# Two layers of cross attention: VectorE's side work is cut into pieces and put off in its order, and GpSimd makes seven of eight low parts where layer 1 runs alone

## What was changed

VectorE's side operations become steps of their own. `put_off` queues them, one is placed per slot of `hook`, no sooner than two slots later, and `drain` places all that are left before a step that needs them or would overtake them. The first cast of a split comes one chunk later, the second three chunks later instead of two outside of the lead; the three-part split of the negated maxima (`neg_parts`) comes one chunk after them; the combining of a unit is cut into 3 (layer 0) or 7 (layer 1) pieces, fuse_exp into 4, fuse_probs into 3 (the first is ScalarE's), the low parts of weights and of x into 2, the end of a value block into 2. The work is otherwise the same, except that the multiplications and the addition of `combine` work on halves. In the tail, GpSimd makes 7 of 8 low parts instead of 5 of 8.

```diff
+    pieces, slot_no = deque(), [0]
+
+    def put_off(*steps):
+
+        for step in steps:
+            pieces.append((slot_no[0] + 2, step))
+
+    def drain():
+        while pieces:
+            o.add(*pieces.popleft()[1])
+
...
         done["splits"] += 1
         o.add("split", u, m, key, i)
 
+        def first():
+            o.add("split_hi", u, m, key, i)
+
+        later.append((now[0] + 1, first))
+
         def lower():
             o.add("lower", u, m, key, i)
             done["part"][i % 2] += 1
             o.note[key[0] + "_split", u, m] = tuple(done["part"])
-        later.append((now[0] + 2, lower))
+        later.append((now[0] + (2 if phase(now[0]) == "lead" else 3), lower))
...
         def w_split():
             o.note["wq_split", u] = done["x_in"]
             o.add("wq_split", u)
+            put_off(*[("wq_split_lo", u, i) for i in range(2)])
...
 
         def q_task(m):
             def go():
+                drain()
                 job = o.open_job("q", u, m)
...
+                    if k == NE - 1:
+                        drain()
                     o.add("v", u, blk, k)
                     if k < NE - 1:
                         yield
+                put_off(("v_hi", u, blk), ("v_rest", u, blk))
...
             return go
 
         def rows_task():
+            if ("neg_parts", g) not in o.nth:
+                settle()
             o.open_job("max_rows", g)
             o.add("max_rows", g)
             rows_done.add(g)
 
         def neg_task():
             o.add("neg", g)
+            later.append((now[0] + 1, lambda: o.add("neg_parts", g)))
...
+            drain()
             o.add("fuse_root", u)
 
-        def fuse_exp():
-            o.add("fuse_exp", u)
-
-        def fuse_probs():
-            o.add("fuse_probs", u)
+        def fuse_exp(i):
+            def go():
+                o.add("fuse_exp", u, i)
+            return go
+
+        def fuse_probs(i):
+            def go():
+                o.add("fuse_probs", u, i)
+            return go
+
+        def idle():
+            pass
+        fusing = [fuse, idle] + [fuse_exp(i) for i in range(4)] + [idle] + [fuse_probs(i) for i in range(3)]
...
             o.add("wo_loads", u)
 
         def w_split():
+            drain()
             o.note["wo_split", u] = done["wo"]
             o.add("wo_split", u)
+            put_off(*[("wo_split_lo", u, i) for i in range(2)])
...
 
         def finish(m):
             def go():
+                drain()
                 job = o.open_job("finish", u, m)
                 for k in range(NM):
                     o.add("finish", u, m, k)
...
     def turn_head(u, h):
+        if h == 0:
+            drain()
         o.open_job("turn_head", u, h)
...
-        o.add("combine", u)
+        put_off(*[("combine", u, i) for i in range(3 if layer == 0 else 7)])
...
             later.popleft()[1]()
         slot_no[0] += 1
+        if pieces and pieces[0][0] <= slot_no[0]:
+            o.add(*pieces.popleft()[1])
         for _ in range(limit):
...
                 score_to(following + 1)
             while values_due:
+                if h == 0 or c == 0 and h == 1:
+                    drain()
                 o.add("values", values_due.popleft(), 1)
             low_to(following)
...
                 o.add("mix", n, 1, k)
                 hook(1 + (len(topq) + len(bgq)) // 8)
             if c == NU - 1:
+                if h == 0:
+                    drain()
                 o.add("values", n, 0)
                 values_due.append(n)
...
 
-    on_pool = [layer_of[n] == 1 and (n < tail or n % 8 in (0, 2, 3, 5, 6)) for n in range(len(chunks))]
+    on_pool = [layer_of[n] == 1 and (n < tail or n % 8 != 4) for n in range(len(chunks))]
...
                     _, u, m, key, i = s
                     w, n = MW[m], SQ if key[0] == "q" else 512
-                    f, h = part_f[0:w, i % 2, 0:n], part_bf[0:w, i % 2, :, 0:n]
+                    f = part_f[0:w, i % 2, 0:n]
                     e.wait_ge(s_bg, job[key] + 1)
                     if i >= 2:
                         e.wait_ge(s_part[i % 2], 48 * (i // 2))
                     e.tensor_copy(f, bank[bank_of[key]][0:w, 0:n]).then_inc(s_free, 1)
+                elif kind == "split_hi":
+                    _, u, m, key, i = s
+                    w, n = MW[m], SQ if key[0] == "q" else 512
                     e.wait_ge(s_free, job[key] + 1)
-                    e.tensor_copy(h[:, 0, :], f).then_inc(s_h0, 1)
+                    e.tensor_copy(part_bf[0:w, i % 2, 0, 0:n], part_f[0:w, i % 2, 0:n]).then_inc(s_h0, 1)
                 elif kind == "lower":
...
                         e.tensor_reduce(neg_max[:, layer, 1, :], mp[:, :, 1:3], AX_X, ALU.max, negate=True).then_inc(s_mx, 1)
-                    i0 = 4 * nth[s]
+                elif kind == "neg_parts":
+                    g = s[1]
+                    layer = UNITS[seq[g][0]][0]
                         e.wait_ge(s_mem, 8)
-                    e.wait_ge(s_mx, i0 + 1)
-                    e.tensor_copy(part[:, 0], value).then_inc(s_mx, 1)
-                    e.wait_ge(s_mx, i0 + 2)
-                    e.tensor_tensor(rest, value, part[:, 0], ALU.subtract).then_inc(s_mx, 1)
-                    e.wait_ge(s_mx, i0 + 3)
-                    e.tensor_copy(part[:, 1], rest).then_inc(s_mx, 1)
-                    e.wait_ge(s_mx, i0 + 4)
...
                     e.tensor_copy(ho[:, :, h, SUM_COL[1] + 1], src[:, :, 2 * DH]).then_inc(s_free, 1)
                 elif kind == "combine":
-                    u = s[1]
+                    _, u, piece = s
                     layer = UNITS[u][0]
                     i0 = comb_base[u]
+                    st = (piece - 1) % ST
+                    half = slice(HEADS * st, HEADS * (st + 1))
                     ho = heads_out[layer][:, :, :, :].rearrange("p s h v -> p (s h) v")
-                    at = attn[:].rearrange("p s h d -> p (s h) d")
+                    at = attn[:].rearrange("p s h d -> p (s h) d")[:, half]
+                    image = ho[:, half, DH:2 * DH] if layer else None
                     rs, rs2 = small[:, layer, :], small[:, 2, :]
-                    if layer == 0:
+                    if piece == 0 and layer == 0:
                         e.wait_ge(s_values, ST * heads0[head_end[u, HEADS - 1] + 1])
+                        e.reciprocal(rs, ho[:, :, SUM_COL[0]]).then_inc(s_comb, 1)
+                        e.tensor_copy(w4.rearrange("p (x n) -> p x n", n=IP), ho[:, :, CTX_COL:CTX_COL + IP]).then_inc(s_comb, 1)
+                    elif piece == 0:
+                        e.wait_ge(s_free, job["turn_head", u, HEADS - 1] + 1)
+                        e.reciprocal(rs, ho[:, :, SUM_COL[1]]).then_inc(s_comb, 1)
+                        e.reciprocal(rs2, ho[:, :, SUM_COL[1] + 1]).then_inc(s_comb, 1)
+                    elif piece <= ST:
+                        e.wait_ge(s_comb, i0 + 1)
+                        e.tensor_tensor(at, ho[:, half, 0:DH], bc(rs[:, half], DH), ALU.mult).then_inc(s_comb, 1)
+                    elif piece <= 2 * ST:
+                        e.wait_ge(s_comb, i0 + 2)
+                        e.tensor_tensor(image, image, bc(rs2[:, half], DH), ALU.mult).then_inc(s_comb, 1)
                     else:
-                        e.wait_ge(s_free, job["turn_head", u, HEADS - 1] + 1)
-                    e.reciprocal(rs, ho[:, :, SUM_COL[layer]]).then_inc(s_comb, 1)
-                    if layer == 0:
-                        e.tensor_copy(w4.rearrange("p (x n) -> p x n", n=IP), ho[:, :, CTX_COL:CTX_COL + IP]).then_inc(s_comb, 1)
-                        e.wait_ge(s_comb, i0 + 1)
-                        e.tensor_tensor(at, ho[:, :, 0:DH], bc(rs, DH), ALU.mult).then_inc(s_comb, 1)
-                    else:
-                        image = ho[:, :, DH:2 * DH]
-                        e.reciprocal(rs2, ho[:, :, SUM_COL[1] + 1]).then_inc(s_comb, 1)
-                        e.wait_ge(s_comb, i0 + 1)
-                        e.tensor_tensor(at, ho[:, :, 0:DH], bc(rs, DH), ALU.mult).then_inc(s_comb, 1)
-                        e.wait_ge(s_comb, i0 + 2)
-                        e.tensor_tensor(image, image, bc(rs2, DH), ALU.mult).then_inc(s_comb, 1)
...
-                elif kind in SPLITS:
-                    name, raw, (hi, lo), nth_of = SPLITS[kind]
-                    for i, (h, f, r) in enumerate(zip(rows_of_chunks(hi.bitcast(F32)), rows_of_chunks(raw), rows_of_chunks(lo))):
-                        e.wait_ge(s_hi[name], 2 * nth_of[s[1]] + i + 1)
-                        e.tensor_tensor(r, f, h, ALU.subtract).then_inc(s_lo[name], 1)
+                elif kind in LOW_SPLITS:
+                    _, u, i = s
+                    name, raw, (hi, lo), nth_of = SPLITS[LOW_SPLITS[kind]]
+                    e.wait_ge(s_hi[name], 2 * nth_of[u] + i + 1)
...
```

More of the change, by code:

```diff
@@ L166, in x_split @@
             o.add("x_split", u)
+            put_off(*[("x_split_lo", u, i) for i in range(2)])
         def q_task(m):
```

(101 more changed lines are left out.)

43 lines of the change are left out of this document (14 added, 29 removed).

## What the kernel has to compute

```python
# layer 0
scores_t = einsum('bhsd,bhtd->bhst', q, k_t) * attn_scale
probs_t = softmax(scores_t)
text_out = einsum('bhst,bhtd->bhsd', probs_t, v_t)
attn_scores = einsum('bhsd,bhnd->bhsn', q, k_ip) * attn_scale
qsem = l2norm(einsum('bhst,bte->bhse', probs_t, text_ehs))
sem = einsum('bhse,bne->bhsn', qsem, l2norm(ip_ehs))
probs_ip = softmax(attn_scores + 0.5 * sem) * spatial_mask[None, None, :, None]
ip_out = einsum('bhsn,bhnd->bhsd', probs_ip, v_ip)
out = (text_out + ip_out) @ W_out + b_out + hidden_states
# layer 1, on the result of layer 0
q = heads(x @ Wq.T); k = heads(text @ Wk.T); v = heads(text @ Wv.T)
out = attend(q, k, v) + attend(q, heads(ip @ Wk_ip.T), heads(ip @ Wv_ip.T))
out = out @ Wo.T + bo + x
```

## The kernel as it stood

| | before |
|---|---|
| measured, median of 3 (us) | 3664.71 (3664.42 to 3669.52) |
| profiled execution, its own time (us) | 3666.47 |
| span of its profile (us) | 3664.7 |
| TensorE matmul busy | 3466.9 us (95%), 24976 instructions |
| VectorE busy | 2224.2 us (61%), 5650 |
| ScalarE busy | 1737.0 us (47%), 3821 |
| GpSimd busy | 1066.1 us (29%), 889 |
| mean granted TensorE clock | 0.977 |
| chain that ended last | PE 83%, DVE 13%, issue 2%, DMA 1%, ACT 1% |

### Its profile

The page is one execution under the profiler, slowest core; times in us unless marked ns, Lnnn a source line. Parts: engine busy times, 40 slices in busy tenths (PEclk is TensorE's granted clock), DMA queues, the critical chain, the costliest instruction groups (busy, mean ns, idle before and its releaser), DMA issues.

```text
span 3664.7 us, 65992 instructions
## 1 busy us (share of the span) xinstructions
PE 3466.9 (95%) x24976; PEld 2943.8 (80%) x24976; DVE 2224.2 (61%) x5650; ACT 1737.0 (47%) x3821; POOL 1066.1 (29%) x889
## 2 busy tenths in 40 slices
PE   6999999999999999999999999999999999999877
PEld 3888878887888787887888887788788898889655
DVE  5444456656565565665656555666666666666787
ACT  1333333544454454454544445445454555555655
POOL 2111000233332322324333332233423322322344
PEclk8999999999999999999999999999999999999878
DMA  5325523324762232243385232232347422222232
GB/s 166 114 69 66 106 79 86 91 67 102 66 118 59 68 78 76 65 108 90 74 83 102 63 84 63 76 106 66 96 68 81 71 49 58 60 55 48 51 81 48
DMA packets 642895, 289.04 MB, mean 79 GB/s; under 512 B 463282, under 2 KB 597634, under 8 KB 642580
## 3 DMA queue, kind: packets, MB, share of 16 engines
q1 hardware_dynamic: 642580, 284.82, 37.1%
HBM read 205.69 MB, written 79.04 MB: 78 GB/s over the span
## 4 chain that ended last, share of the span: by engine, by line
PE 83%; DVE 13%; issue 2%; DMA 1%; ACT 1%; POOL 0%; SPq 0%; POOLq 0%; DVEq 0%; ACTq 0%
PE acc L927 8%; PE acc L934 8%; PE acc L929 8%; PE acc L930 7%; PE acc L935 7%; PE acc L928 7%; PE score L897 4%; PE score L978 3%; PE spare L978 3%; PE score L899 3%; PE av L965 3%; PE av L969 3%; PE score L1016 2%; DVE prob_lo L1195 2%; PE spare L1016 2%
## 5 line engine op out<-in xcount | busy, mean ns | idle before, releaser
L1122 ACT ACTIVATE prob<-score 128x512 f32<-128x512 f32 x1219 | 729.2, 598 | 1626.6 <-PE score L899 1607.3
L1445 POOL TENSOR_TENSOR prob_lo<-prob,prob_hi 128x512 fp32r<-128x512 f32 x593 | 781.2, 1319 | 1587.0 <-ACT prob_hi L1125 1586.7
L927 PE MATMUL acc<-tok_v,prob_hi 128*128 128x300 f32 x2240 | 905.3, 404 | 1.2 <-POOL tok_lo L1474 0.7
L929 PE MATMUL acc<-tok_lo,prob_hi 128*128 128x256 f32 (+1 forms) x2560 | 763.3, 298 | 0.6 <-POOL tok_lo L1474 0.6
L934 PE MATMUL acc<-tok_v,prob_lo 128*128 128x278 f32 (+1 forms) x2560 | 749.9, 293 | 6.5 <-DVE prob_lo L1195 6.4
L1125 ACT ACTIVATE prob_hi<-score 128x512 fp32r<-128x512 f32 x1219 | 725.4, 595 | 0.0
L930 PE MATMUL acc<-tok_lo,prob_hi 128*128 128x256 f32 (+1 forms) x2560 | 722.1, 282 | 0.0
L935 PE MATMUL acc<-tok_v,prob_lo 128*128 128x256 f32 (+1 forms) x2560 | 720.7, 282 | 0.0
L928 PE MATMUL acc<-tok_v,prob_hi 128*128 128x256 f32 x2240 | 630.3, 281 | 0.0
L1195 DVE TENSOR_TENSOR prob_lo<-prob,prob_hi 128x512 fp32r<-128x512 f32 x687 | 510.6, 743 | 85.5 <-ACT prob_hi L1125 85.2
L929 PEld LDWEIGHTS acc<-tok_lo,prob_hi 128*128 128x128 f32 (+1 forms) x2560 | 487.5, 190 | 8.0 <-issue 4.6
(11 more groups left out here) (317 smaller groups left out, 5228.8 us busy)
## 6 DMA issues: line engine op xcount, KB each, us to landing
k_ring<-k_scr SPq DMA_DIRECT2D x160, 384.0 KB
tok_v<-v_scr SPq DMA_DIRECT2D x160, 176.0 KB, 3.3
v_ring<-v_scr SPq DMA_DIRECT2D x160, 148.5 KB, 3.4
ctx_t<-in_ctxT SPq DMA_DIRECT2D x8, 2048.0 KB, 10.6
q_ring<-q_scr SPq DMA_DIRECT2D x160, 96.0 KB
v_scr<-v_stage SPq DMA_DIRECT2D x32, 440.0 KB, 2.6
k_scr<-part_bf SPq DMA_DIRECT2D x32, 384.0 KB, 2.6
v_scr<-v_stage SPq DMA_DIRECT2D x36, 330.0 KB, 9.8
```

Source lines behind the costliest of these rows:

```text
L927: e.matmul(out_a[:, 0:SEG + VCOLS], p_hi, tok_v[0:kk, c, seg, v_lo:v_lo + SEG + VCOLS], start=first, stop=False)
L929: e.matmul(out_a[:, t0:t0 + SEG], p_hi, tok_lo[0:kk, c, seg * SEG:(seg + 1) * SEG], start=False, stop=False)
L1122: e.activation(prob[:, es, :], bank_s[:, :], ACT.Exp, scale=SCALE)
L1445: e.tensor_tensor(prob_lo[:, ps, :], prob[:, es, :], prob_hi.bitcast(F32)[:, ps, :], ALU.subtract).then_inc(s_low[1], 1)
```

## Expected

The prediction took TensorE to bound the kernel and summed 3665 - 30 (waits on VectorE) - 10 (low parts moved to GpSimd in the last 265 us) = 3625 us, between 3590 and 3668 us.

## On the chip

New time over old: 0.9842, so faster.

The changed kernel takes 3608.22 us (median of 4 runs, 3603.99 to 3615.64), beside 3666.91 us for the kernel before on the same chip. The ratio is 0.9842, with a 95% interval of 0.9823 to 0.9861: faster by 1.6%, some 58 us.

A forecast was written before the change was run, and what follows sets the result against it.

The forecast's parts named there:

- the body is bound by TensorE and its waits on VectorE are the thing to win: From 400 to 3400 us: TensorE busy all but 93 of 3000 us; waits on VectorE about 75 us.
- 30 of 75 us: From 400 to 3400 us: of about 75 us that TensorE waits on VectorE, 30 us were expected back.
- bursts and not volume: From 400 to 3400 us: VectorE is only 61% busy, so TensorE waits behind bursts in VectorE's order.
- the 40%: From 400 to 3400 us: expected share of TensorE's 75 us of waits on VectorE to come back, 30 us.
- the two largest waits: From 400 to 3400 us: matmuls of the maxima waiting for VectorE's reductions, 15.9 and 9.9 us in 17 waits.
- the prediction's list of bursts: VectorE's low halves of a weight, two casts of a split, combining and fusing steps, four steps behind each negated maximum.
- moving 33 low parts to GpSimd takes 30 us off VectorE and brings 10 us: Last 265 us: VectorE's 206 us lose 30, GpSimd's 114 us gain 45, TensorE's 18.8 us wait shrinks; 10 us won.
- The way to the slower side: Near the end: 0.5 us for each of 33 low parts, some 4 us more, no gain elsewhere: 3685 us; slower 0.12.

## Afterwards

### Why the prediction was right in its time and main cause, and where a step missed

**The main cause is shown.** TensorE lost time in the woven part (2765 of 3665 us, where the chunks of both layers alternate) because VectorE's side work stood in blocks in its one order: reductions that hand a PSUM bank back waited behind them. With the queue of pieces taken out and all else of the change kept, the kernel took 3670.62 us, against 3608.22 us for the change and 3664 to 3667 us for the kernel before: without the queue nothing of the gain is left. In the woven part the gaps of TensorE went from 87 us to 41 us with the change, and were 83 us with all of it but the queue.

**That the body is bound by TensorE and its waits on VectorE are the thing to win: right.** 46 of the 87 us came back where the prediction counted 30 of 75 us. The 75 us were themselves too low: the waits on VectorE in the view that the prediction read, from 400 to 3400 us, sum to 88 us. VectorE's busy time there moved only from 1705 to 1694 us, so bursts and not volume was the right reading of a VectorE that is 61% busy. The term that was mis-sized is the 40%, a guess at how many waits a piece per slot resolves: the two largest waits fell from 25.8 to 6.0 us, 77% and not 40%.

**The prediction left the clock out: a term of the sum that was missing.** The granted clock was read as 0.99 and taken as nothing to win. The time at half clock in the woven part fell from 47.8 to 20.5 us, worth some 14 us. This figure is rough: with five of eight low parts on GpSimd in the tail, and nearly the same gaps in the woven part, that time was 6.8 us. With combining alone put back in one block, gaps rose by 17 us and half-clock time by 17 us, and the kernel took 3641.32 us.

**What blocks count.** Undone one at a time, by the ratios to the kernel before, combining in one block cost some 30 us, value blocks in one block 18 us, the casts of splits at their old places 16 us, and the parts of the negated maxima nothing that could be measured (3 us). The end of a value block, the second largest of these, was not in the prediction's list of bursts, and the parts of the negated maxima were. These shares aren't independent: the later casts of splits were also in the kernel without the queue, and brought it nothing. The low halves of weights and x and the fusing weren't run alone; the traces have 10 and 3 us of gaps fewer behind them.

**That moving 33 low parts to GpSimd takes 30 us off VectorE and brings 10 us: wrong.** In the tail (the last part, of layer 1 alone) 31 parts moved, and TensorE's waits for low parts fell from 24 to 7 us as meant, but VectorE's busy time there stayed, 197.3 us before and 196.9 us after, and the tail grew from 248.5 to 254.7 us. With five of eight on GpSimd again the kernel took 3605.26 us, the tail 253.1 us, and VectorE was busy in it for 199.3 us, 2.4 us more. The step that failed is to count a low part's 896 ns as free once it is gone: VectorE's small operations got longer by 20 of the 27 us that were taken off it, because GpSimd was at work during more of them. And a wait taken away was not time won: TensorE's time without a matmul stayed at 67 us, as its wait for the parts of the negated maxima, not seen before, came to 11.8 us.

**The way to the slower side**, low parts that stand late on GpSimd and pieces drained late, 3685 us in all, didn't come: TensorE's waits for GpSimd's low parts in the tail are 1.7 and 1.6 us.

**What stays open.** The start grew from 73.8 to 79.0 us and was 73.2 us without the queue, so the queue costs those 5 us; through which piece wasn't isolated. The tail was 5 to 13 us longer than before in every variant, with either share of GpSimd, either place of the negated maxima's parts, and with and without the queue; in the changed kernel it is 6 us. The traces show in what: TensorE's busy time in the tail was 181 us before and 187 to 190 us in all seven kernels since, for the same matmuls, with 83 us at half clock before and 95 to 108 us since, while its time without a matmul was 67 us before and 64 to 73 us since. Why the clock stays low for longer there wasn't found.

So the total, 3625 us forecast and 3608 us measured, is nearer than its terms, and that is luck: the woven part gave 65 us where 30 were counted, and the start, the lead and the tail took 14 us back where the tail was to give 10, so two errors partly cancelled.

### What to carry to other kernels

Where the bounding engine waits for an engine that is only 60% busy, read the timeline of that engine just before a wait: if what it did was a block of side work that nobody needed yet, cut it up and let the operations that hand buffers back go between the pieces. A gap costs more than its length where the granted clock falls behind it, so look at both. Before you move work from VectorE to GpSimd, look at how long VectorE's other operations on SBUF are with and without GpSimd at work beside them; the relief can be spent there.

### What the runs showed of the hardware

**VectorE's multiplications, subtractions and casts on SBUF wait for a GpSimd subtraction on SBUF that is under way; its reductions don't.** The first multiplication of `combine` in layer 1 takes 1757 to 1761 ns in the woven part and 758 ns in the tail, with the same shape. The block shown above has the cause:

```profile
2444.65 1.27 POOL L1445 TENSOR_TENSOR prob_lo<-prob,prob_hi 128x512 fp32r<-128x512 f32 x1 [2.12 <-ACT prob_hi L1125]
```

GpSimd's low part starts at 2444.65 us and takes 1.27 us, VectorE's multiplication starts at 2444.84 us and ends at 2446.60 us; from GpSimd's end at 2445.92 us to there it is 0.68 us, about the time that it takes alone. In all six such multiplications of the woven part GpSimd was at work when they began, and all six ended 0.68 us behind its end; in the two of the tail it was not. The subtraction of 128x4 or 128x8 elements in the negated maxima takes some 170 ns, or 1112 to 1203 ns where it began while GpSimd was at work (12 times before the change, each ending 19 to 30 ns behind GpSimd's end). The cast of 128x4 elements there (L1314) takes 178 ns at the median, and 682 ns in the 18 cases that began while GpSimd was at work. Its durations in the tail (minimum, median, maximum), before, after, and with five of eight low parts on GpSimd:

```profile
L1316 DVE TENSOR_TENSOR max_r<-neg_max,row_parts x14: 172/173/1193, 3423.1 to 3625.0; 128x8 f32<-128x8 f32 x14
```

```profile
L1387 DVE TENSOR_TENSOR max_r<-neg_max,row_parts x14: 171/1174/1194, 3367.0 to 3574.4; 128x8 f32<-128x8 f32 x14
```

```profile
L1387 DVE TENSOR_TENSOR max_r<-neg_max,row_parts x14: 170/173/1269, 3361.4 to 3567.0; 128x8 f32<-128x8 f32 x14
```

The median went from 173 to 1174 ns with the change and back to 173 ns with the old share: 3, 9 and 4 of the 14 began while GpSimd was at work. Over the 14 groups of the tail the negation and the four steps behind it went from 31.1 to 50.8 us of VectorE's time; the low parts that it gave away were 26.7 us (43.0 to 16.3 us). With the old share the five took 35.2 us. The reductions don't care, out of PSUM or out of SBUF: the one of 512 columns out of PSUM (L1295) takes 684 ns on average beside GpSimd and 688 ns without, the one of `val_raw` out of SBUF (L1275) 188 and 191 ns. The Trainium skill has this in "SBUF — State Buffer", section "SBUF: two separate sides": VectorE and GpSimd share a pair of ports under an exclusive lock for a whole instruction, and a VectorE operation with two SBUF inputs takes part in it against a GpSimd operation that reads SBUF; whoever comes second waits for the other's end. The trace agrees: 1760 against 758 ns, with the multiplication's last 0.68 us behind GpSimd's end.

**Gaps of 1 to 3 us come with half clock, but not each of them.** In the woven part before, each of the 14 stretches at half clock began within 3 us behind the end of a gap of 1.2 to 2.3 us, or at most 0.3 us before that end. The 26 gaps of over 1.5 us stood beside 47.8 us at half clock, the 6 of the change beside 20.5 us, the 12 of the kernel with combining in one block beside 37.5 us. The number of gaps doesn't settle it: with 5 such gaps the kernel with five of eight low parts on GpSimd had 6.8 us at half clock, and with 8 the kernel with the casts of a split at their old places had 20.5 us.
